# Attention in groups of 8 heads of one 128-token tile, with a tile's first feed-forward part placed between the half steps of the other tile's attention

### Which function is being tuned?

```python
x = x + tanh(g_xattn[0]) * attn0(layernorm(x), ctx)   # softmax(q k / 4) v, then Wc
x = x + tanh(g_ffn[0])   * ffn0(layernorm(x))         # activations to 8 bits by the row's maximum, weights to -1/0/1
                                                      # by mean |w|: bitlinear(gelu(bitlinear(x, w1)), w2)
x = x + tanh(g_xattn[1]) * attn1(layernorm(x), ctx)   # the same attention, with biases
x = x + tanh(g_ffn[1])   * ffn1(layernorm(x))         # x W + b + softmax-routed rank-8 experts, relu, the same again
```

### What does the change do?

A group is now 8 heads of one 128-token tile: the groups of tile 0 come first, then those of tile 1. A layer is 32 units of one exponential each (4 heads x 128 tokens). A second score is two matmuls of 256 columns where it was one of 512, a step has 8 products with V of 128 columns where it had 4 of 256, and the second scores have 3 PSUM banks where they had 4. Tables say what each engine does besides, behind which unit. In attention 0, units 13 to 31 carry tile 0 through the attention output, the residual, layer norm, quantisation, gelu and the rounding, and hold the keys of layer 1 and four of its key stacks. Between the attentions stand the rest of tile 0's feed-forward part, tile 1's attention output, the values of layer 1 and the queries of tile 0. Tile 1's gelu part runs in the ramp of attention 1, and its down product, residual, layer norm and queries in that attention's first units. ScalarE now takes the |w| sums of the first weight and the groups' product copies. The idle-tile matmuls between the attentions are dropped, except 6 in the ramp. The last feed-forward part is kept, but for the order of GpSimd's weight splits and layer norm one tile at a time.

In the diff "..." marks what is left out; the three `attention` loops are of ScalarE, VectorE and TensorE in this order, each followed by what stands between and behind the attentions.

```diff
-LEAD = (8, 4)
+LEAD = 4
...
-S2_BANKS, PVB, TB = (2, 3, 4, 7), 5, 6
+S2_BANKS, PVB, TB, FB = (2, 3, 4), 5, 6, 7
+K_BANKS = ((0, FB), (1, 1))
+V_BANKS = ((PVB, FB), (3, 3))
 XT_BANKS = (6, 2)
 Q_BANKS = (7, 5)
+KS_BANKS = ((1, 4, 2, 4, 2, 4, 2, 4), (0, 1, 0, 1, 2, 4, 2, 4))
 KS_ON = ("adaaaaaa", "aaaaaaaa")
+QS_BANKS = (3, 6, FB, FB, FB, FB, FB, FB)
+AT_BANKS = ((FB, PVB), (FB, FB))
+XQ_BANKS = (FB, PVB)
+UP_BANKS = ((FB, 0), (PVB, FB))
+TH_BANKS = (FB, 3)
...
-prob = sb("prob", [P, 2, GH, TQ])
+prob = sb("prob", [P, 3, 2 * GH, P])
...
+UNITS, PIECES = 32, 2 * GH
+def group(N):
+    layer, n = divmod(N, GROUPS)
+    return layer, *divmod(n, 2)
...
+PER_UNIT = ((1,) * 20, (1, 1, 1, 1, 0, 0, 1, 1, 1, 1, 2, 2) + (1,) * 8)
+MT_AT = ((4, 12, 20), (4, 12, 20))
...
+W_STEPS, W_MEANS = (2, 5, 8, 10), 12
+SUMS = 2 + len(W_STEPS)
+PE_RAMP = ({1: [("keys", 0)], 3: [("keys", 1), ("stack", 2)], 4: [("stack", 3), ("values", 0)], 5: [("values", 1)],
+            6: [("stack", 4)], 7: [("stack", 5), ("values", 2), ("values", 3)], 9: [("stack", 6)], 10: [("stack", 7)]},
+           {2: [("up", 1)], 4: [("idle", 1)], 5: [("idle", 1)], 7: [("idle", 2)], 9: [("hidden", 1)]})
+PE_UNITS = ({1: [("queries", 2)], 4: [("queries", 3)], W_MEANS: [("means", 0)], 13: [("columns", 0)],
+             19: [("columns", 1), ("keys", 0)], 20: [("out", 0), ("keys", 1)], 24: [("xq", 0)],
+             25: [("up", 0), ("keys", 2)], 26: [("keys", 3)], 28: [("stack", 0)], 29: [("stack", 1)],
+             30: [("stack", 2)], 31: [("stack", 3)]},
+            {0: [("down", 1)], 3: [("normal", 1)], 4: [("project", 1)], 5: [("queries", 6)], 6: [("queries", 7)],
+             13: [("columns", 0)], 19: [("columns", 1)], 20: [("out", 0)], 24: [("normal", 2)], 29: [("columns", 2)]})
+ACT_UNITS = ({1: [("queries", 2)], 2: [("tanh", 0)], 4: [("queries", 3)], 13: [("columns", 0)], 19: [("columns", 1)],
+              21: [("keys", 0)], 24: [("xq", 0)], 25: [("gelu", 0)], 26: [("keys", 1)], 27: [("round", 0)],
+              28: [("stack", 0)], 29: [("stack", 1)], 30: [("stack", 2)], 31: [("stack", 3)]},
+             {0: [], 3: [("normal", 1)], 4: [("project", 1)], 5: [("queries", 6)], 6: [("queries", 7)],
+              13: [("columns", 0)], 19: [("columns", 1)], 24: [("normal", 2)], 29: [("columns", 2)]})
+DVE_UNITS = ({1: [("queries", 2)], 4: [("queries", 3)], 13: [("scales", 0)], 14: [("scales", 1)], 15: [("scales", 2)],
+              16: [("clip", 0)], 20: [("residual", 0)], 21: [("keys", 0)], 22: [("norm", 0)], 23: [("quantise", 0)],
+              24: [("clip", 1)], 25: [("maxima", 0)], 26: [("keys", 1)], 27: [("round", 0)]},
+             {0: [("residual", 3)], 2: [("norm", 3)], 4: [("project", 1)], 5: [("queries", 6)], 6: [("queries", 7)],
+              20: [("residual", 4)], 22: [("norm", 4)], 24: [("low", 0)]})
...
+    def gelus(t):
+        load_table(ACT.Gelu, 2 * t + 1)
+        act.wait_ge(xs_chain, 3 * t + 3)
+        for h in range(2):
+            act.wait_ge(up_full, 2 * t + h + 1)
+            A.activation(hid0[:, h * 512:(h + 1) * 512], PS[:, UP_BANKS[t][h], :], ACT.Gelu,
+                         scale=gs1[:, t:t + 1]).then_inc(gelu, 1)
+        load_table(ACT.Exp, 2 * t + 2)
+    def round_half(t):
+        act.wait_ge(h_scale, t + 1)
+        A.activation(hid0[:, 512:HID], hid0[:, 512:HID], ACT.Identity, bias=magic[:, 0:1],
+                     scale=hsc[:, t:t + 1]).then_inc(h_round1, 1)
...
+    def attention(layer):
+        for u in range(UNITS):
+            i = UNITS * layer + u
+            if u % 8 == 1 and u > 8:
+                take_products(i // 8 - 1)
+            exp_scores(i)
+            if u in [m + 1 for m in MT_AT[layer]]:
+                place_maxima(4 * layer + 1 + [m + 1 for m in MT_AT[layer]].index(u))
+            also(layer, u)
+        take_products(4 * layer + 3)
...
+    hidden_columns(0)
+    key_stack(1, 4)
+    for k in range(KT):
+        attention_columns(0, 1, k)
+    key_stack(1, 5)
+    columns(1, 0, xnT, xt_read)
+    key_stack(1, 6)
+    project(0)
+    query_stack(4)
+    key_stack(1, 7)
+    quantised_columns(1)
+    query_stack(5)
+    gelus(1)
+    round_half(1)
+    place_maxima(4)
+    hidden_columns(1)
...
+    def attention(layer):
+        for u in range(UNITS):
+            i = UNITS * layer + u
+            for q in pieces(layer, u):
+                maximum(q)
+            if u % 8 == 2 and u > 8:
+                normalise(i // 8 - 1)
+            if u in [m + 1 for m in MT_AT[layer]]:
+                place_maxima(4 * layer + 1 + [m + 1 for m in MT_AT[layer]].index(u))
+            if layer == 0 and u in W_STEPS:
+                weight_sums(W_STEPS.index(u))
+            also(layer, u)
+            if layer == 0 and u == 30:
+                dve.wait_ge(ld["bias"], 2 * DMA)
+                V.tensor_scalar(bvo[:, 1, :], bvo[:, 1, :], tg[:, 1:2], None, ALU.mult).then_inc(bo_scaled, 1)
+        normalise(4 * layer + 3)
...
+    hidden_columns(0)
+    residual(1)
+    values(0)
+    norm(1)
+    residual(2)
+    project(0)
+    norm(2)
+    quantise(1)
+    values(1)
+    query_stack(4)
+    query_stack(5)
+    for r, q in enumerate(ramp_pieces(1)):
+        maximum(q)
+        if r == 5:
+            hidden_maxima(1)
+        if r == 7:
+            hidden_integers(1)
+        if r == PIECES:
+            place_maxima(4)
+    hidden_columns(1)
     attention(1)
+    residual(5)
+    norm(5)
+    low_columns(1)
...
+        for pp in range(2):
+            p = GH * hh + 2 * b + pp
+            last = mm(PS[:, S2_BANKS[i % len(S2_BANKS)], pp * TQ:(pp + 1) * TQ], KS[:, p, tt * P:(tt + 1) * P],
+                      QS[:, 2 * p:2 * p + 2, tokens(t)], start=True, stop=True)
...
+        for a in range(2):
+            for j in range(GH):
+                h = GH * a + j
+                last = mm(PS[32 * j:32 * j + 32, PVB, a * P:(a + 1) * P], VS[:, tt, PIECES * hh + h, :],
+                          probs[T % len(probs)][:, h, :], start=(tt == 0 and a == 0), stop=(tt == NT - 1 and a == 1),
+                          tile_position=(0, 32 * j))
         last.then_inc(pv_done, 1)
...
+    def ramp(layer):
+        for r, q in enumerate(ramp_pieces(layer)):
+            if r == PIECES + 1:
+                transpose_maxima(4 * layer)
+            score_for_max(q)
+            for what, n in PE_RAMP[layer].get(r, ()):
+                if layer == 0 and what == "keys":
+                    keys(0, 1, n)
+                elif layer == 0 and what == "values":
+                    values(0, *divmod(n, 2))
+                elif layer == 0 and what == "stack":
+                    key_stack(0, n)
+                else:
+                    also(layer, what, n)
+        for b in range(2):
+            score_for_exp(UNITS * layer + b)
     def attention(layer):
+        for u in range(UNITS):
+            i = UNITS * layer + u
+            if u + 2 < UNITS:
+                score_for_exp(i + 2)
+            for q in pieces(layer, u):
+                score_for_max(q)
+            if u % 8 == 2 and u > 8:
+                transpose_products(i // 8 - 1)
+            if u > 0 and u % 2 == 0:
+                times_v(i // 2 - 1)
+            if u in MT_AT[layer]:
+                transpose_maxima(4 * layer + 1 + MT_AT[layer].index(u))
+            for what, n in PE_UNITS[layer].get(u, ()):
+                also(layer, what, n)
+        times_v(16 * layer + 15)
...
+    hidden_columns(0)
+    key_stack(1, 4)
+    transpose_products(3)
+    down(0)
+    for t in range(2):
+        values(1, 0, t)
+    for k in range(KT):
+        attention_columns(0, 1, k)
+    key_stack(1, 5)
+    output(0, 1)
+    columns(1, 0)
+    key_stack(1, 6)
+    project(0)
+    query_stack(4)
+    for t in range(2):
+        values(1, 1, t)
+    quantised_columns(1)
+    key_stack(1, 7)
+    query_stack(5)
+    ramp(1)
     attention(1)
+    transpose_products(7)
+    keep_clock(8, 1)
+    attention_columns(1, 1, 1)
+    output(1, 1)
+    keep_clock(15, 1)
+    columns(2, 1)
+    keep_clock(6, 1)
...
```

More of the change, by code:

```diff
@@ L217, in wait_key_stack, with wait_query_stack @@
             eng.wait_ge(ks_act if who == "a" else ks_dve, stacks_on(layer, p, who))
[L219 to L231, removed]
+        def wait_query_stack(eng, n):
+            eng.wait_ge(qs_act, n + 1)
+            eng.wait_ge(qs_dve, n + 1)
@@ L359, in columns, with queries, project @@
                 act.wait_ge(xt_full, QT * n + t + 1)
[L360 to L366, removed]
+                bank = FB if n else XT_BANKS[t]
+                copy(dst[:, :, tokens(t)], PS[:, bank, 0:D].rearrange("p (k t) -> p k t", k=KT), s)
+            def queries(o):
+                act.wait_ge(q_full, o + 1)
+                high(Qp[:, 0, o, :], PS[:, Q_BANKS[o], 0:TQ], None, q_hi)
+            def project(t):
+                act.wait_ge(q_full, KT + t + 1)
+                for o in range(KT):
```

(195 more changed lines are left out.)

825 lines of the change are left out of this document (327 added, 498 removed).

### What does the profiler show before the change?

The page is one execution under the profiler, slowest core; times in us unless marked ns, Lnnn a source line. Parts: engine busy times, 40 slices in busy tenths (PEclk is TensorE's granted clock), DMA queues, the critical chain, the costliest instruction groups (busy, mean ns, idle before and its releaser), DMA issues.

```text
span 156.7 us, 3075 instructions; the slowest of 8 cores (154.9 to 156.7 us)
## 1 busy us (share of the span) xinstructions
PE 142.6 (91%) x872; PEld 85.4 (55%) x872; DVE 101.0 (64%) x220; ACT 82.0 (52%) x156; POOL 36.1 (23%) x35
## 2 busy tenths in 40 slices
PE   5878999699989999989999977899999999999992
PEld 1345587464535445664464554554555455489691
DVE  5407877879998366795956179888886135412762
ACT  0726177877465764338890346458485920121820
POOL 7161000000000792100001019999900000100000
PEclk9999999999999999999999999999999999999999
DMA  3936999990000000000000000000000000000002
GB/s 94 190 135 197 287 263 334 337 211 26 4 0 0 0 4 0 0 2 0 0 6 0 0 0 0 4 0 2 2 4 0 0 4 0 0 2 4 0 0 69
DMA packets 3440, 8.54 MB, mean 55 GB/s; under 512 B 768, under 2 KB 1280, under 8 KB 2912
## 3 DMA queue, kind: packets, MB, share of 16 engines
q1 hardware_dynamic: 2704, 7.49, 17.4%
q10 hardware_dynamic: 720, 0.85, 1.7%
HBM read 8.08 MB, written 0.26 MB: 53 GB/s over the span
## 4 chain that ended last, share of the span: by engine, by line
PE 72%; DVE 10%; issue 7%; DMA 5%; ACT 3%; POOL 0%; DVEq 0%; SPq 0%; ACTq 0%; POOLq 0%
PE PS L970 11%; PE PS L983 10%; PE PS L939 9%; PE PS L851 5%; DMA ctxT_s<-ctxT 5%; PE PS L890 4%; PE PS L859 4%; PE PS L1205 4%; PE PS L880 4%; PE PS L952 3%; DVE mneg L604 3%; PE PS L1236 3%; PE PS L908 2%; PE PS L1084 2%; PE PS L994 2%
## 5 line engine op out<-in xcount | busy, mean ns | idle before, releaser
L604 DVE TENSOR_REDUCE mneg<-PS 128x1 f32<-128x512 f32 x64 | 41.5, 686 | 7.2 <-PE PS L939 6.0
L939 PE MATMUL PS<-KS,QS 128*128 128x512 f32 x64 | 27.4, 444 | 2.4 <-DVE QS L595 1.6
L970 PE MATMUL PS<-QS,KS 128*128 128x512 f32 x64 | 24.3, 430 | 2.2 <-ACT KS L371 1.4
L851 PE MATMUL PS<-idle 128*128 128x512 bf16 x88 | 23.7, 409 | 1.9 <-DVE idle L534 1.9
L338 ACT ACTIVATE QS<-PS 64x512 fp32r<-64x512 f32 (+1 forms) x22 | 13.0, 589 | 13.9 <-PE PS L952 11.3
L393 ACT ACTIVATE prob<-PS 128x512 f32<-128x512 f32 x32 | 16.9, 607 | 5.5 <-PE PS L970 5.5
L393 ACT ACTIVATE hid<-PS 128x512 f32<-128x512 f32 x32 | 17.3, 619 | 1.1 <-PE PS L970 0.6
L970 PEld LDWEIGHTS PS<-QS,KS 128*128 128x128 f32 x64 | 11.1, 188 | 11.3 <-issue 10.4
L939 PEld LDWEIGHTS PS<-KS,QS 128*128 128x128 f32 x64 | 11.6, 188 | 10.1 <-issue 8.6
L851 PEld LDWEIGHTS PS<-idle 128*128 128x128 bf16 x88 | 8.6, 104 | 12.2 <-issue 6.0
L265 POOL TENSOR_TENSOR rs<-rs,mhalf 128x2 f32<-128x2 f32 x4 | 2.8, 699 | 46.9 <-DVE rs L549 46.9
(11 more groups left out here) (151 smaller groups left out, 219.0 us busy)
## 6 DMA issues: line engine op xcount, KB each, us to landing
W<-ffn_w SPq DMA_DIRECT2D x2, 1024.0 KB, 14.7
w1f<-ffn_w SPq DMA_DIRECT2D x1, 1024.0 KB, 7.2
w2f<-ffn_w SPq DMA_DIRECT2D x1, 1024.0 KB, 9.9
ctxT_s<-ctxT SPq DMA_DIRECT2D x2, 256.0 KB, 7.7
wo_s<-wo SPq DMA_DIRECT2D x2, 256.0 KB, 10.7
BRf<-ranks_out SPq DMA_DIRECT2D x1, 480.0 KB, 17.0
X<-x SPq DMA_DIRECT2D x1, 256.0 KB, 3.9
wk_s<-wk ACTq DMA_DIRECT2D x1, 256.0 KB, 4.4
```

What stands on the lines that cost most here:

```text
L604: V.tensor_reduce(mneg[:, g % 2, j // 2, qt, col:col + 1], PS[:, s1_bank(layer, PIECES * g + QT * j + qt)[0], :], AX.X, ALU.max, negate=Tr ...
L851: mm(PS[:, bank, 0:cols], idle[:, 0:P], idle[:, 0:cols], start=True, stop=True)
L939: mm(PS[:, bank, :], QS[:, GH * g + j, qt * P:(qt + 1) * P], KS[:, 2 * g + j // 2, :], start=True, stop=True).then_inc(s1_full, 1)
L970: mm(PS[:, S2_BANKS[i % len(S2_BANKS)], :], KS[:, 2 * g + pr, tt * P:(tt + 1) * P], QS[:, GH * g + 2 * pr:GH * g + 2 * pr + 2, :].rearrang ...
```

### How fast was the old version?

| what | before |
|---|---|
| time, median of 3 | 158.01 us (157.41 to 158.11) |
| profiled execution, its own time | 158.23 us |
| span of its slowest core (core 2) | 156.7 us |
| spans of all 8 cores | 154.9 to 156.7 us |
| mean granted TensorE clock of the cores | 0.997 to 1.000 |
| PE (TensorE matmul) busy | 142.6 us, 91% |
| of it, matmuls on the idle tile | 23.7 us, 88 instructions |
| DVE (VectorE) busy | 101.0 us, 64% |
| ACT (ScalarE) busy | 82.0 us, 52% |
| POOL (GpSimd) busy | 36.1 us, 23% |

### What happened to the run time?

The edit cost 33.7% of the run time.

The kernel with the change takes 211.1 us (median of 4 runs, 209.97 to 212.26) against 158.06 us before: 1.337 times as long (95% interval 1.329 to 1.345), 53 us slower. The forecast was 152.8 us, faster.

The account below looks back on a forecast made before the run. It took both attentions as bound by TensorE and the 31.70 us between them as a chain of short dependent steps. Terms: -18.7 + 9 + 2 + 4 + 1 - 2 = -4.7 us, some 153 us; predicted 152.8 us, range 147 to 159.

Parts of the forecast that it names:

- Attention 0, forecast +9 us: Attention 0 takes in half of the middle stage; each engine comes to 29 to 36 us, so 38 us: +9.
- attention 1, forecast +4: The steps of attention 1 take tile 1's down product, norm and queries: +4 us.
- The stage between the attentions, forecast -16.7 us with its ramp: Between the attentions 13 us are left, -18.7 us; attention 1's ramp takes tile 1's gelu part, +2 us.
- The products with V in smaller pieces, forecast +1 us: Products with V, 10.2 us for half of them, cost +1 us in smaller pieces.
- The first ramp and the end, forecast -2 us: Shorter chains of one tile in the first ramp and behind attention 1 give -2 us.
- The strongest way to end slower: Waits for table loads or shared banks hold up attention: attention 0 +15, attention 1 +8, 162 us; chance of slower 0.14.

Follow-up runs that it names:

- the loop stripped further: Changed kernel with the other tile's parts outside the attentions, query stacks 2 and 3 in the first ramp, and ScalarE's products copy behind the exponential: 228.93 us.

### Why was the prediction wrong?

It missed in direction and size. The main cause of the 53 us is that both attentions became bound by waits between engines: together they took 110.0 us, 58.4 more than before, while their busiest engine, TensorE, was busy for 73% and 78% of them on the profiled core (96% and 99% before). Results of one tile go back and forth between the engines and hold up the attention loop in several queues, while the forecast added up busy times.

- **Attention 0, forecast +9 us, measured +33.1, and attention 1, forecast +4, measured +25.3: the step that failed.** The forecast took the work that each engine would have in attention 0, 29 to 36 us, and put the stage's length near the largest. (Its own terms add up to 34, 33 and 29 us.) For attention 1 it gave +4 without a sum. The trace after has TensorE busy 44 of 60.2 us there, VectorE 33.0 and ScalarE 29.6. TensorE's 44 is itself more than forecast, since part of it ran at the half level. Of the 58 us that both attentions gained, 17.4 and 15.5 us left when the other tile's parts were moved out, and 15.7 and 9.8 us stayed. So the parts cost two and four times what the forecast gave them, and the loop's own 25.5 us had no term. Some of the 15.5 us is clock, which rose from 0.83 to 1.00 there. In a queue of fixed order, a part that has to go from TensorE to ScalarE or VectorE and back holds up the scores, maxima and exponentials behind it: 6.2 us between two exponentials for one tile's quantisation, 4.7 for its gelu with two table loads, where a unit took 0.8. Of the 6.2 us, 3.0 left when GpSimd's weight splits were moved away from it.
- **The new loop as such, not in the sum.** With all those parts outside, the attentions still took 41.4 and 35.7 us against 25.7 and 25.9. The smaller instructions are not likely to be it: in the kernel before they changed the time by a factor of 1.001 (0.999 to 1.003). The fourth score bank is worth 3.1 us there, both attentions together 1.8. With the loop stripped further attention 1 took 34.2 us at a granted clock of 1.00, with ScalarE waiting 8.9 us for scores (2.8 before). The order of the queues is the likely cause; that is argued and not shown, and three banks under the new order were not tested apart from it.
- **The stage between the attentions, forecast -16.7 us with its ramp, measured -7.7.** The forecast halved the work and with it, silently, the time. But the stage is a chain of short instructions, and for the shortest of them one tile takes about as long as two: a 128x1 step took 0.16 us where the 128x2 step took 0.17. With all parts moved out of the attentions this stage took 76.1 us, against 42.4 for both tiles together. How much of that is the longer chain and how much the clock (0.67 there, 1.00 before) or GpSimd's work beside it was not separated. So putting the parts into the attentions gained 19.5 us (230.6 to 211.1 us), and yet the change lost 53: all of it together, the form of one tile at a time took 230.6 us where the kernel before on the same chip took 158.8.
- **The clock, not in the sum.** It was 1.00 before, with 88 idle-tile matmuls in the waits, of which 48 are left, and 0.885 to 0.941 by core after. What it costs is an estimate: about 10 us by a line through span and clock of the 8 cores, some 3 us by what added idle matmuls brought, which took 1.9 us off the time and restored only part of the clock. By the larger one the change at full clock would still cost some 43 us.
- **VectorE beside GpSimd, not in the sum.** GpSimd's weight splits now ran while VectorE normalised and quantised; with all but the last split moved to where GpSimd idles, the time fell from 211.1 to 205.3 us (one run).
- **The products with V in smaller pieces, forecast +1 us: 0 in the kernel before.** A group of 16 was busy 0.64 us at full clock, as one of 8 had been. In the changed kernel they were busy 24.2 us in all, against 19.9; how much of that is the lower clock was not separated.
- **The first ramp and the end, forecast -2 us: -0.3.**
- **The sum.** Its terms give -4.7 us from 158.0, so 153.3 us; the 152.8 us stated is 0.5 lower, which changes nothing in the above.
- **The strongest way to end slower**, as the forecast named it, was that every wait holds up scores and exponentials alike. That was the right mechanism, but with +15 and +8 us for the attentions it was sized at half and a third of what came, and with a chance of 0.14 it was treated as the exception. The rows spoke for it: 31.7 us of middle with VectorE busy 20.0, ScalarE 16.2 and TensorE partly on idle matmuls is a stage bound by waits, and such waits move with the work.

### What carries over to other kernels?

Before work is moved into a loop that keeps an engine 95% busy, count the engine crossings of what is moved, not its busy time: with fixed queues each crossing is paid by all engines unless the consumer stands far enough behind the producer to find it done. Splitting a chain of short instructions by tiles doubles their number, and here hardly shortened the shortest of them; expect it to pay only where the halves overlap each other. And look at which engines will newly run side by side, and where the matmuls that keep the clock up will be missing.

### What did the runs show of the hardware that was not expected?

- Some VectorE instructions that read and write SBUF took several times their time while a GpSimd instruction ran: 0.41 us became up to 2.38 (128x256 f32, normalisation), 0.29 became 1.79 and 2.81 (f32 to bf16). With GpSimd's splits moved the second kind took 0.29 both times; the 2.36 us one of the first kind, beside the W2 split that was left in place, stayed. A reduction from SBUF (128x256 to 128x1) took 0.42 us while a GpSimd instruction ran (76.33 to 78.23), and 0.41 in the kernel before. The Trainium skill, SBUF — State Buffer, section "SBUF: two separate sides", says that a GpSimd instruction and a VectorE instruction in a two-port mode, or with two inputs in SBUF, share one pair of ports by an exclusive lock, which the first to start holds for its whole instruction. The traces agree for the conversion to bf16: the 1.79 us instruction (78.48 to 80.27) stood beside a GpSimd instruction of 1.93 us (78.19 to 80.12) and ended just behind it, where sharing at half speed would have given some 0.6 us, an estimate of twice 0.29.
- Products with V on 32 columns of weights cost the same as 16 instructions of 128 columns or 8 of 256: a group was busy 0.64 us in each form, at full clock.
- Granted clock: 1.00 in all stages of the kernel before, with TensorE busy 0.85 to 0.99 of the four stages read, and 0.67 in the 77 us stage between the attentions of the kernel with the parts outside, where it was busy 47.8 us.
